# Two-layer graph network: messages stored in halves, x and first-layer rows moved two tiles at a time, buffers laid over dead keys

## The diff under test

The four parts of the messages become two halves, each with a buffer of its own. x is copied once to a table laid out by place in the tile, and x1's table is laid out the same way, so that one transfer moves the rows of two tiles. `hm`, `hmT` and `carry_in` move into keys of the gathered rows that are no longer needed.

```diff
-PARTS = 4
+PARTS = 2
...
+    xtab = nc.dram_tensor("x_table", [NODES, TILES, C], F32).ap()
+    x1tab = nc.dram_tensor("x1_table", [NODES, ROUNDS, C], F32).ap()
...
-                carry_room = msb("carry_room", [P, 4 * P])
-                hm = msb("hm", [NODES, NT, C])
-                hmT = msb("hmT", [P, HALVES, NT, NODES])
+        def hm(f):
+            return kv[:NODES, 1 - f.par, 0:NT, 0:C]
+        def hmT(f):
+            return kv[:, 1 - f.par, NT:2 * NT, 0:HALVES * NODES].rearrange("p t (h n) -> p h t n", h=HALVES)
+        def carry_in(r):
+            return kv[:H, r.par, 2 * NT:2 * NT + 2, 0:C].rearrange("p a (b n) -> p a b n", b=2)
...
+            sp.wait_ge(ld_x0, 16)
+            sp.wait_ge(ld_x, 16)
+            sp.dma_start(xtab.rearrange("n j c -> n (j c)"), x_all[:, 0:TILES, :].rearrange("n j c -> n (j c)")
+                         ).then_inc(x_kept, 16)
...
-            def load(r):
+            def load_queries(r):
                 wait(sp, qe_used[1], r.nth(QB, -QB))
                 sp.dma_start(qb_r[:, r.par, :, :] ...
-                wait(sp, xs_ready, r.before)
-                sp.dma_start(xb[:NODES, r.par, :], x[bass.ds(r.number * NODES, NODES), :]).then_inc(x_loaded[r.par], 16)
+            def load_pair(r):
+                wait(sp, xs_ready, r.number)
+                sp.dma_start(xb[:NODES, :, :].rearrange("n j c -> n (j c)"), pair(xtab, r.i)).then_inc(x_loaded, 16)

             def store_x1(f):
                 sp.wait_ge(x1_ready, f.done)
-                sp.dma_start(x1tab[bass.ds(f.tile * NODES, NODES), :], x1[:NODES, f.par, :]).then_inc(x1_stored, 16)
+                sp.dma_start(pair(x1tab, f.tile_pair), x1[:NODES, :, :].rearrange("n j c -> n (j c)")).then_inc(x1_stored, 16)
-            def store_messages(f):
-                for b in range(PARTS):
-                    sp.wait_ge(m_evac[1], f.nth(MB, b + 1 + MB))
+            def store_messages(f, b):
+                sp.wait_ge(m_evac[1], f.nth(MB, MB // PARTS * (b + 1) + MB))
+                w = RT // PARTS * C
+                sp.dma_start(mtab_n[bass.ds(f.tile * NODES, NODES), b * w:(b + 1) * w],
+                             mstage[:, b, :, :].rearrange("p r c -> p (r c)")).then_inc(m_stored[b], 16)

             def l0(r):
                 if not r.final:
-                    load(r.next())
+                    load_queries(r.next())
                 if r.older:
-                    store_messages(r.older)
-                if not r.first:
+                    store_messages(r.older, 0)
+                if r.par == 0:
+                    load_pair(r)
+                if r.older:
+                    store_messages(r.older, 1)
+                if r.par == 0 and r.older:
                     store_x1(r.last())
...
                 if c % (CHUNKS // PARTS) == 0:
-                    if b < 2:
-                        act.wait_ge(m_stored[b + 2], f.stores_before() + 16)
-                    else:
-                        act.wait_ge(m_stored[b - 2], f.stores() + 16)
+                    wait(act, m_stored[b], f.stores_before())
...
-                wait(dve, x1_stored, f.stores_before())
+                wait(dve, x1_stored, f.pairs_before())
```

More of the change, by code:

```diff
@@ L62, in __init__ @@
         self.tile = 2 * i + (par - ROUNDS if again else par)
+        self.tile_pair = i - ROUNDS // 2 if again else i
         self.number = 2 * i + par
@@ L80, in loads, with pairs_before @@
         return self.i * (16 * n) + 16 * n
+    def pairs_before(self):
+        return self.i * 16
     def stores_before(self):
         return self.i * 32 + 16 * self.par
-    def stores(self):
-        return self.i * 32 + 16 * (self.par + 1)
     def last(self):
@@ L155, in build @@
     qtab = nc.dram_tensor("query_table", [ROUNDS * NODES, 2 * C], F32).ap()
-    x1tab = nc.dram_tensor("x1_table", [ROUNDS * NODES, C], F32).ap()
+    xtab = nc.dram_tensor("x_table", [NODES, TILES, C], F32).ap()
+    x1tab = nc.dram_tensor("x1_table", [NODES, ROUNDS, C], F32).ap()
     mtab = nc.dram_tensor("message_table", [ROUNDS * NODES * RT, C], F32).ap()
@@ L192, in build @@
         base = sb("base", [P, ROUNDS])
-        nmask = sb("nmask", [P, TILES, NT])
         calpha = sb("calpha", [P, ROUNDS, NT])
@@ L236, in build @@
             skips = tsb("skips", [P, NT])
+            nmask = tsb("nmask", [P, TILES, NT])
             xmT_r = tsb("xmT_r", [P, 2, NT, HALVES, SN], F32R)
@@ L260, in build @@
                 FB = msb("FB", [P, 2, H, U])
-                carry_room = msb("carry_room", [P, 4 * P])
-                carry_in = carry_room[:H, :].rearrange("p (k n) -> p k n", k=4)
                 carry = msb("carry", [H, 2, P + 1])
                 hN = z
-                hm = msb("hm", [NODES, NT, C])
-                hmT = msb("hmT", [P, HALVES, NT, NODES])
                 x1T_r = msb("x1T_r", [P, 2, 2, HALVES, NODES], F32R)
@@ L281, in build @@
         g_local = S[:, 0, :]
-        g_acc = carry_room[:NODES, 0:C + H]
+        g_acc = kv[:NODES, 1, 10, 0:C + H]
         g_lines = kv[:, :, :, :].rearrange("p b u c -> p (b u c)")
@@ L312, in build @@
         t_stored, q_stored = sems("t_stored", 2), sems("q_stored", 2)
-        q_loaded, x_loaded = sems("q_loaded", 2), sems("x_loaded", 2)
+        q_loaded, x_loaded, x_kept = sems("q_loaded", 2), sem("x_loaded"), sem("x_kept")
         idx_ready, oh_ready = sems("idx_ready", 2), sem("oh_ready")
@@ L338, in build @@
         l_landed = [sems(f"l_landed{q}_", 2) for q in range(LB)]
-        l_x = sems("l_x", 2)
+        l_x = sem("l_x")
         l_z, l_st, l_mv, l_sd, l_rstd, l_y = (sem(n) for n in (
@@ L472, in _, with pair @@
             sp.wait_ge(tables_over, 1)
-            def load(r):
+            def pair(table, i):
+                return table[:, bass.ds(i * 2, 2), :].rearrange("n j c -> n (j c)")
+            def load_queries(r):
                 wait(sp, qe_used[1], r.nth(QB, -QB))
@@ L484, in store_messages @@
-            def store_messages(f):
-                for b in range(PARTS):
-                    sp.wait_ge(m_evac[1], f.nth(MB, b + 1 + MB))
-                    w = RT // PARTS * C
-                    sp.dma_start(mtab_n[bass.ds(f.tile * NODES, NODES), b * w:(b + 1) * w],
-                                 mstage[:, b % 2, :, :].rearrange("p r c -> p (r c)")).then_inc(m_stored[b], 16)
+                sp.dma_start(pair(x1tab, f.tile_pair), x1[:NODES, :, :].rearrange("n j c -> n (j c)")).then_inc(x1_stored, 16)
@@ L496, in l0 @@
-                if not r.first:
+                    store_messages(r.older, 0)
[4 more added lines that the diff above has]
+                if r.par == 0 and r.older:
                     store_x1(r.last())
-            load(Round(sp, 0, 0))
+            sp.wait_ge(x_kept, 16)
+            load_queries(Round(sp, 0, 0))
             sp.dma_start(wa[:, :, :, :], Wa.rearrange("t (h p) n -> p t h n", p=P)).then_inc(ld_wa, 16)
@@ L500, in _ @@
             rounds(sp, l0)
-            store_messages(Round(sp, LAST, 0))
+            for b in range(PARTS):
+                store_messages(Round(sp, LAST, 0), b)
             store_x1(Round(sp, LAST, 1))
-            store_messages(Round(sp, LAST, 1))
-            sp.wait_ge(x1_stored, 16 * ROUNDS)
+            for b in range(PARTS):
+                store_messages(Round(sp, LAST, 1), b)
+            sp.wait_ge(x1_stored, 8 * ROUNDS)
             def l1(r):
-                wait(sp, l_z, r.before)
-                sp.dma_start(xb[:NODES, r.par, :], x1tab[bass.ds(r.number * NODES, NODES), :]).then_inc(l_x[r.par], 16)
+                if r.par == 0:
+                    wait(sp, l_z, r.number)
+                    sp.dma_start(xb[:NODES, :, :].rearrange("n j c -> n (j c)"), pair(x1tab, r.i)).then_inc(l_x, 16)
@@ L560, in tile0 @@
                 def tile0(f):
-                    sp.dma_start(xb[:NODES, f.par, :], x[bass.ds(f.tile * NODES, NODES), :]).then_inc(x_loaded[f.par], 16)
+                    if f.par == 0:
+                        sp.dma_start(xb[:NODES, :, :].rearrange("n j c -> n (j c)"), pair(xtab, f.tile_pair)
+                                     ).then_inc(x_loaded, 16)
                     with sp.Fori(0, WINDOWS) as w:
@@ L565, in tile0 @@
                         take(sp, g_next, 1)
-                    store_x1(f)
-                    store_messages(f)
+                    if f.par == 1:
+                        store_x1(f)
+                    for b in range(PARTS):
+                        store_messages(f, b)
                 tiles(sp, tile0)
-                sp.wait_ge(x1_stored, 2 * 16 * ROUNDS)
+                sp.wait_ge(x1_stored, 2 * 8 * ROUNDS)
                 def tile1(f):
-                    sp.dma_start(xb[:NODES, f.par, :], x1tab[bass.ds(f.tile * NODES, NODES), :]).then_inc(l_x[f.par], 16)
+                    if f.par == 0:
+                        sp.dma_start(xb[:NODES, :, :].rearrange("n j c -> n (j c)"), pair(x1tab, f.tile_pair)
+                                     ).then_inc(l_x, 16)
```

(30 more changed lines are left out.)

## The computation

```python
# layer 0
k, q, v = (typed_linear(x, W, ntype, 3).reshape(n, 8, 32) for W in (Wk, Wq, Wv))
kw, mv = per_edge_type(k[src], Ratt), per_edge_type(v[src], Rmsg)
a = (kw * q[dst]).sum(-1) * pri[etype] / sqrt(32)
attn = softmax of a over the edges of each dst
h = typed_linear(segment_sum(mv * attn[..., None], dst), Wa, ntype, 3)
alpha = sigmoid(skip)[ntype][:, None]
x = layernorm(x + h * alpha + x * (1 - alpha))
# layer 1
msg = einsum('nf,rfo->rno', x, weight)[rel_type, src] * norm
gate = sigmoid(einsum('nf,rf->rn', x, gate_weight)[rel_type, src])
x = layernorm(x + relu(segment_sum(msg * gate, dst)))
```

## Where the time went without the edit

| what | value |
|---|---|
| median time | 1738.57 us |
| profiled execution, its own time | 1742.19 us |
| its span | 1740.6 us |
| mean granted TensorE clock | 0.886 |
| TensorE matmul busy | 1364.9 us (78%) |
| VectorE busy | 920.2 us (53%) |
| ScalarE busy | 494.3 us (28%) |
| GpSimd busy | 902.5 us (52%) |
| chain that ended last | PE 49%, POOL 23%, issue 10%, DMA 7%, DVE 6% |
| SyncE and ScalarE queue (q1) | 47774 packets, 116.71 MB |
| aggregation matmuls start, two tiles in a row | 701.36 and 731.19 us |

### Profiler output for the unedited kernel

The page is one execution under the profiler, slowest core; times in us unless marked ns, Lnnn a source line. Parts: engine busy times, 40 slices in busy tenths (PEclk is TensorE's granted clock), DMA queues, the critical chain, the costliest instruction groups (busy, mean ns, idle before and its releaser), DMA issues.

```text
span 1740.6 us, 21399 instructions
## 1 busy us (share of the span) xinstructions
PE 1364.9 (78%) x6758; PEld 1138.0 (65%) x6758; DVE 920.2 (53%) x1940; ACT 494.3 (28%) x1069; POOL 902.5 (52%) x905
## 2 busy tenths in 40 slices
PE   6798888836999999999999999994655465565553
PEld 5688888835878787888878787873443343444442
DVE  5733336348777777877787777742223322223310
ACT  3222222322454545445454545452000000000000
POOL 1041000057565656656565656503777777777773
PEclk9799999967999999999999999997677868767777
DMA  7343335556676766767676767634444444444442
GB/s 147 109 123 116 114 120 186 192 181 180 184 246 207 237 224 217 240 201 246 200 241 204 246 201 242 217 90 122 116 116 119 120 116 117 116 115 119 120 115 64
DMA packets 103848, 286.54 MB, mean 165 GB/s; under 512 B 20805, under 2 KB 40409, under 8 KB 100661
## 3 DMA queue, kind: packets, MB, share of 16 engines
q0 software_dynamic: 56032, 169.34, 32.6%
q1 hardware_dynamic: 47774, 116.71, 21.0%
HBM read 189.33 MB, written 96.65 MB: 164 GB/s over the span
## 4 chain that ended last, share of the span: by engine, by line
PE 49%; POOL 23%; issue 10%; DMA 7%; DVE 6%; ACT 3%; SPq 1%; DVEq 0%; POOLq 0%; ACTq 0%
POOL kv L642 23%; PE bank L828 13%; PE bank L851 11%; PE bank L720 6%; PE bank L786 6%; DMA kv_table<-tstage 4%; PE bank L804 4%; PE bank L728 3%; PE bank L774 2%; DVE onehot_r L1351 2%; PE bank L742 2%; DMA message_table<-mstage 1%; PE bank L748 1%; PE bank L796 1%; DMA x_all<-in_x 1%
## 5 line engine op out<-in xcount | busy, mean ns | idle before, releaser
L626 POOL DMA_INDIRECT kv<-kv_table,idx x416 | 470.9, 1132 | 290.2 <-DVE idx L1346 166.9
L642 POOL DMA_INDIRECT kv<-message_table,rows x416 | 395.0, 950 | 199.4 <-issue 126.4
L940 PE MATMUL bank<-kv,onehot_w 128*121 128x256 f32 x832 | 299.4, 537 | 237.9 <-DMA kv<-message_table,rows 237.9
L940 PEld LDWEIGHTS bank<-kv,onehot_w 128*121 128x121 f32 x832 | 222.0, 274 | 315.3 <-DMA kv<-message_table,rows 150.0
L828 PE MATMUL bank<-wr_r,x1T_r 128*121 128x512 f32 x1248 | 325.8, 404 | 4.0 <-ACT mstage L1084 3.1
L828 PEld LDWEIGHTS bank<-wr_r,x1T_r 128*121 128x121 f32 x1248 | 217.5, 183 | 56.1 <-ACT mstage L1084 8.2
L1084 ACT ACTIVATE mstage<-bank,gate 121x256 f32<-121x256 f32 x416 | 171.7, 473 | 182.2 <-PE bank L828 125.6
L1499 DVE SCALAR_TENSOR_TENSOR z<-bank,xb 121x256 f32<-121x256 f32 x26 | 11.0, 424 | 374.2 <-PE bank L940 228.8
L851 PE MATMUL bank<-kv,onehot_r 128*121 128x264 f32 x832 | 204.2, 395 | 0.0
L851 PEld LDWEIGHTS bank<-kv,onehot_r 128*121 128x121 f32 x832 | 151.5, 187 | 29.6
L1162 ACT ACTIVATE sd<-mv,eps 121x1 f32<-121x1 f32 x26 | 7.7, 294 | 529.0 <-DVE mv L1505 529.0
(11 more groups left out here) (136 smaller groups left out, 1414.7 us busy)
## 6 DMA issues: line engine op xcount, KB each, us to landing
message_table<-mstage SPq DMA_DIRECT2D x104, 484.0 KB
kv_table<-tstage SPq DMA_DIRECT2D x26, 1210.0 KB
kv<-kv_table,idx POOLq DMA_INDIRECT x416, 5.8
kv<-message_table,rows POOLq DMA_INDIRECT x416, 2.8
query_table<-qstage_r SPq DMA_DIRECT2D x26, 242.0 KB
qb_r<-query_table SPq DMA_DIRECT2D x26, 242.0 KB
kv<-in_Wr POOLq DMA_DIRECT2D x2, 2048.0 KB, 12.3
xb<-in_x SPq DMA_DIRECT2D x26, 121.0 KB
```

The lines of the kernel that those rows point to most:

```text
L626: pool.indirect_dma_start(kv[:, par, u, 0:2 * C], None, ktab, bass.IndirectOffsetOnAxis(ap=idx[:, par, u:u + 1], axis=0)).then_inc(kv_land ...
L642: pool.indirect_dma_start(mrows[:, r.q, u, :], None, mtab, bass.IndirectOffsetOnAxis(ap=rows[:, 1, r.number, u:u + 1], axis=0)).then_inc(l ...
L940: last = mm(b_l[r.q][:NODES, 0:C], onehot_w[:, r.q, u, :], mrows[:, r.q, u, :], start=(u == 0), stop=(u == U - 1))
```

## On the chip

New time over old: 1.0243, so slower.

| | before | after |
|---|---|---|
| median time | 1737.62 us (8 runs, 1734.28 to 1740.97) | 1779.57 us (8 runs, 1774.88 to 1781.60) |
| ratio of the runs | | 1.0243, 95% interval 1.0228 to 1.0258 |
| profiled execution, its span | 1740.6 us | 1773.4 us |
| first aggregation matmul of the first layer (weight load) | 405.1 us | 409.0 us |
| first message gather of the second layer | 1197.24 us | 1231.83 us |

A forecast was written before the change was run, and what follows sets the result against it. The prediction took TensorE, busy 725.5 of 790 us in the first layer's tiles, as the bound. It summed 1738.6 + 25 (queue waits) + 1 (layers' meeting) = 1765 us, lowered to 1760 for slack, range 1733 to 1788.

The forecast's parts named there:

- transfers that queue on SyncE: First layer's tiles: x1 pair and queries land late behind a 968 KB half; at most 50 us, half taken, 25 us.
- Nothing counted for ScalarE's wait for a store: First layer's tiles: ScalarE's 2.59 us wait goes, but TensorE wants the chunks behind it only later; counted as nothing.
- The rate of the queue, 93 KB/us: SyncE's queue before the change: 1452 KB pass from a tile's last message part to the landing releasing ScalarE, about 15.5 us.
- The wait of TensorE forecast for the tile behind the x1 pair: Every second first-layer tile: queries land at 732.0 but are wanted at 728.59; about 3.4 us, overlapping VectorE's x1 wait.
- The 0.8 us forecast for the other tile: First-layer tiles without an x1 pair ahead of the queries: waits of about 0.8 us each.
- Half of the 50 us of waits, less 5 us for slack, and nothing else in the first layer: First layer: at most 4.2 x 12 = 50 us of waits, 25 taken; 1765 lowered to 1760 us for slack.
- Where the layers meet, about 1 us more: End of first layer: last store of 968 KB takes 3 us more, ScalarE's waits about 2 us fewer.
- Leaving out the second layer: Second layer: paced by GpSimd's gathers, back to back in both kernels; counted as nothing.
- The rival that the time would not rise, as larger rows go faster: First layer: half nearly as fast as a part, loads land in slack; about 1735 us; faster 0.18, within 0.2% 0.22.

## Review

### Why the forecast direction and mechanism held, and where its sizes failed

**The main cause.** Forecast were 1760 us (1733 to 1788), by transfers that queue on SyncE; measured are 1779.57, so the rise of 42 us is twice the forecast one. The change puts one store of 968 KB (a half of a tile's messages) where one of 484 KB (a quarter) stood, and every second tile a store of 242 KB where one of 121 KB stood, directly ahead of the load of the next tile's queries in SyncE's queue. The queries then land 14.7 us after the half's issue, and TensorE waits for them 23.2 us in all; VectorE waits 24.7 us for the x1 store, at the same time. This was forecast and is shown: with the x1 pair issued ahead of the second half, and nothing else moved, the kernel took 1749.18 us instead of 1779.57; with four parts again, and pairs and overlaid buffers kept, 1742.09 us; with halves but single tiles of x1, 1760.51 us. Each of them keeps most of the change, and the time follows the KB that stand ahead of the queries from the last message store on: 968 or 1210 by turns in the changed kernel, 1089 in each tile with single tiles of x1 (1760.51 us), 968 with the x1 pair issued first (1749.18 us), 484 or 726 by turns with four parts (1742.09 us), and 605 in the kernel before (1737.62 us).

**Nothing counted for ScalarE's wait for a store: right.** It was 50.4 us in the kernel before and is gone after. With the queries and the x1 store both issued sooner, no engine waits for a transfer on this queue between 420 and 1180 us, and the tiles take 29.83 to 29.87 us; before, with ScalarE's wait, two in a row started 29.83 us apart.

**The rate of the queue, 93 KB/us: about right, somewhat low.** It was worked out from 716.40 us, where the x1 store is issued; the part of 484 KB that it starts with was issued at 715.84 us, so 1452 KB took 16.1 us, 90 KB/us. As the landings were counted from the same point, they move little by this. After the change 1210 KB took 11.6 us (104 KB/us) and 1452 KB 14.7 us (99 KB/us). The wait of TensorE forecast for the tile behind the x1 pair was 3.4 us; measured were eleven of 0.85 to 2.60 us, 2.1 us in the mean. The 0.8 us forecast for the other tile did not come: it takes 29.86 us.

**Half of the 50 us of waits, less 5 us for slack, and nothing else in the first layer: the step that failed.** The stalls of TensorE, 23.2 us, are near the half (25 us), and that is in part luck. The half was a discount without a working of its own; one of its reasons, gaps in the queue, is not borne out, as the next part was issued at 720.20 us, 4.4 us behind the first, when even at 104 KB/us only about 450 of the 968 KB ahead of it can have gone. No further 5 us went into slack. The tiles became 29.7 us longer: from first to last aggregation (405.49 to 1152.52 us before, 409.44 to 1186.18 us after) 747.0 us became 776.7. Two things were missing from the sum:

- TensorE's clock. Behind four of the eleven stalls the granted clock was 0.50 of full speed, that is 1.2 instead of 2.4 GHz, for about 3 us; those stalls had lasted 2.28 to 2.60 us. Before the change the clock read 1.00 from 480 to 1080 us. The pairs of tiles with such a fall take 63.9 us in the mean and the others 61.8 (59.7 before), so about 8 us are the clock's. Together with the stalls that is 31 us; the first two tiles, where the clock is low for some us in both kernels, took 1.5 us less, which gives the 29.7. A stall of 2.53 us kept its clock and one of 2.28 us did not, so the length of the stall alone does not decide. (The Trainium skill, page "TensorE: Matmul & The Clock Gate", section "What's actually happening", says that a gate lets through a share of the clock's pulses by how busy the array has been recently. By that rule a stall can be paid twice, and this trace agrees for four stalls of eleven.)
- The stage before. The first aggregation starts 4 us later in the changed kernel (409.0 us instead of 405.1), and 3 to 8 us later in the kernels of the experiments. From the third on of the six steps that the chain shows, the stores of the key and value table take 12.1 to 12.8 us of the chain in a step instead of 10.4 to 10.7. The diff changes no instruction of these steps, and the copy of x is not to blame: with the queries and the x1 store both issued sooner the kernel took 1746.60 us without that copy and 1746.28 us with it. The cause stays open.

**Where the layers meet, about 1 us more: right.** From the last aggregation group to the first message gather it takes 45.65 us after and 44.72 before; the last store takes 2.3 us more (forecast 3) and the work ahead of it 1.3 us less (forecast 2). Leaving out the second layer, 543.4 us before and 541.6 after, missed 1.8 us.

The profiled pair of executions differs by 32.8 us and the medians by 42; the trace explains the first number: 29.7 in the tiles, 4 ahead of them, 0.9 behind them and 1.8 less in the second layer. The other 9 us come from which executions were profiled, one of the slowest before (1742.19 us, median 1737.62) and one of the fastest after (1775.12 us, median 1779.57). What differs between executions of one kernel was not seen; a differing number of falls of the clock would be one way, and is not shown.

**What each wait costs.** With the queries loaded one tile sooner but the x1 store left behind the half, the kernel took 1757.05 us; with both moved, 1746.28. The late x1 store, left alone, still costs 10.8 us, by way of VectorE's weighing and the aggregation behind it; taking the late queries away first had given 22.5 us. The two waits overlap in the changed kernel, so the shares hold for this order only.

**The rival that the time would not rise, as larger rows go faster: no.** 1452 KB took 16.1 us with parts of 4 KB rows and 14.7 us with a half of 8 KB rows, about a tenth faster, where twice as fast was wanted. (The Trainium skill, page "DMA: Bandwidth & Descriptors", section "Why a DMA increments its semaphore by 16 and not by 1", says that a transfer is spread over the largest number of engines up to 16 that divides the outer size of both sides. For 121 rows that gives 11, an estimate from this page; no run here shows on how many it ran.)

### What to carry to other kernels

A queue that runs in program order has no spare time of its own: before merging stores, write down what stands behind them, when it is wanted, and how long the sum of KB ahead takes at the rate that the trace shows. Merging made the bytes only about a tenth cheaper here, but it made them come in larger lumps just where a load with some 3 us of slack stood behind (an estimate from the queue's rate before). Of the 42 us, issuing that load ahead of the lump gave back 22.5, issuing a store whose data had long been ready ahead of it 30.4, and both 33.3. And an engine's long waits for a transfer, as ScalarE's 50 us, may cost nothing, while short ones of the pacing engine cost their length and sometimes the clock.

### What the runs showed of the hardware

- In the changed kernel TensorE, otherwise nearly full, stalled eleven times for the queries. Four of the five stalls of 2.28 to 2.60 us were followed by about 3 us at half the clock, with the six message matmuls at 2.88 us instead of 1.62; none of the six of 0.85 to 2.19 us was, nor was any of up to 1.2 us in the kernel with halves but single tiles of x1.
- The SyncE queue moved about 90 KB/us where its stores had rows of 4 KB and 99 to 104 KB/us where they had rows of 8 KB, beside gathers of 256 KB every 1.25 us. With no gather running, behind the first layer's last tile, three halves issued at 1210.17, 1216.37 and 1223.03 us had all landed by 1231.07 us: at least 139 KB/us.
- The stores of the key and value table took 10.4 to 10.7 us of the chain in a step (from the third on) before and 12.1 to 12.8 us in all changed kernels, though the diff changes no instruction of them.
